# Recommender kernel on one core: order of the setup loads, of the active-edge flags, of table stores and of the last sums

## The chip, the cores and the metric

The kernel runs on one core of one Trainium2 chip. The metric is the device time in microseconds (us); lower is better. Engines are named as in the profile: PE (matrix products), PEld (weight loads), DVE (vector engine), ACT (scalar engine), POOL (GpSimd), SP (sync engine, here only a DMA queue). ACT and POOL issue DMAs too.

## What is computed

There are N = 62500 nodes with embeddings of 64 numbers and E = 125000 edges (src, dst).

```python
deg = segment_sum(ones(E), dst, N)
dis = where(deg > 0, rsqrt(maximum(deg, 1)), 0)
norm = dis[src] * dis[dst]
x = node_emb; out = x / 4
for _ in range(3):
    x = segment_sum(x[src] * norm[:, None], dst, N); out = out + x / 4
ce = cate_table[cate.T] * (cate.T != 0)[..., None]
cate_emb = layer_norm(ce.reshape(E, 320) @ Wc + bc)
cont_emb = layer_norm(batch_norm(cont.T) @ Wq + bq)
seq = layer_norm(relu(concat(cate_emb, cont_emb)) @ Wm + bm)
y = concat(out[src], out[dst], seq) @ Wf + bf
```

y is one number an edge. As y is linear in out, the kernel projects the nodes on the two halves of Wf first and runs the three graph layers on two numbers a node.

## The kernel before, in words

**Superblocks.** The edges are cut into NSB = 125 superblocks of 1000 edges, numbered 0 to 124 here. All engines walk through them in the same order, which `superblocks` (L85) writes out, and each engine's `body` is called once for each. A superblock has NKT = 50 steps `v`: five category columns times ten chunks of 125 table rows. In a plain step DVE (L1591; for the first chunk of a column ACT, L1028 and L1037) makes a one-hot of 1000 edges and PE multiplies it with the table chunk in two matmuls of 500 columns (L877). One-hots lie in a ring of 10, so DVE can be 10 steps ahead of PE. Other work of the superblock is put between at fixed steps: variances (L851), feature product (L842), last product (L857), and on ACT and DVE what belongs to them. DVE prepares the next superblock's categories at step 40 (L1535, the "shift").

**Gathered columns.** In early superblocks an entry `cats` names columns that need no one-hots: POOL gathers the edges' table rows by indirect DMA (`rows_of`, L587, one DMA for each of 8 tiles and column, indices in `slot_c`), one superblock ahead, and PE adds them with 8 small matmuls a column (L830).

**The graph in between.** Superblocks 0 to 11 count the degrees on PE (`graph=(0, r)`) while DVE packs edges into lists. Superblock 12 (`nodes=0`) reads the degrees on DVE (`degree_steps`, from L1490; one list entry a step from step 5). Superblock 13 has `flags=True` and gathers two columns: POOL stores `dis` to DRAM and, in `flag_gathers`, gathers `dis[src]` for the SLOTS = 160 list columns, one indirect DMA each; DVE computes `un = x * dis` and its maximum at steps 5 and 6. Superblock 15 (`scale=True`) makes the table of the first layer. Superblock 24 (`active=True`) waits for all 160 gathers, keeps the edges whose source has a non-zero `dis`, packs them in 31 entries of `active_steps` (one a step from step 5), and ends with `s_act`. POOL gathers the rows of the first layer's table only after `s_act`. Three superblocks for each layer follow (25 to 33); each has its 48 active tiles multiplied on PE (L806), with the weights scaled on ACT (L1017). In the third of them `node_steps` runs on DVE from step 34: read the sums, multiply by `dis`, take the maximum, add to the output, four empty steps, then scale and write the table `utab` (L1473 to L1476). POOL stores it (`store_table`, one DMA, waited for) and starts the next layer's gathers.

**Gathers of the output.** After the third layer POOL stores `out`, gathers `out[dst]` for the lists and scatters it into `yd_d` (L692), and then gathers `out[src]` for all 1000 columns into `ys`, in turns of 22 (L587, drained at L729). At its very end it loads `yd_d` back (L753).

**End.** When all superblocks are done, DVE adds `yd`, a constant and `ys` (L1670), multiplies two rows of the last layer norm (L1672) after ACT's logarithm and exponential (L1104, L1106), adds both (L1673), and SP stores y in one DMA (L560).

**Setup.** SP issues wc, bcb, the transposed table tabT, the continuous features (cont), then 20 small parameter loads (`par`, L478), then from L496 on what depends on computed data. ACT issues the category loads (L931), the edge ends (L934), the `slot_c` loads (L936, NSLOT = 32 superblocks in runs of 96 bytes), the four loads of w4 (L940), and then begins sums and squares of cont (L947, L951). PE makes the table product (L772) once tabT is there; DVE takes its maximum; POOL casts the categories (L578) and reduces the maximum over partitions (L580). DVE then works its list in program order: parameters, means (L1190), table scaling, splitting of cont into three parts, keys, constants, and L1277 after POOL's second reduction `call` (L582), which opens the superblocks. HEADS splits a transfer of 125 partitions into 112 and 13.

```python
HEADS = ((0, 112), (112, P))
def flag_gathers():
    pool.wait_ge(s_dis, 1)
    ...
    for t in range(SLOTS):
        if t == ROUND:
            reduce_max(0)
        if t == SLOTS - ROUND:
            pool.wait_ge(s_merged, 1)
        gather(flags[:, t:t + 1], dis_d, packed[:, 0, t:t + 1], s_flag)
    store_table(0)
```

## Time and profile before

| | |
|---|---|
| median of 3 runs | 3588.91 us (3588.86 to 3602.86) |
| the profiled execution's own time | 3606.98 us |
| its span | 3604.9 us |
| busy: PE, DVE, POOL, ACT | 3356.5, 3163.2, 2698.6, 2627.1 us |
| mean granted TensorE clock | 0.976 of full speed |

The profiled execution lasts 18.07 us longer than the median, and its time is 2.08 us more than its span. Times inside the profile count from the span's start. An engine's idle time before an instruction stands in square brackets with what ended it; idle time of an engine that is not the bound costs nothing.

### The profile page before, as it was taken

Reading aid. Unit: us, or ns where it says so; the run is one execution under the profiler, and the core shown is the slowest. Engines: PE = TensorE matmul, PEld = TensorE weight load, DVE = VectorE, ACT = ScalarE, POOL = GpSimd, SP = SyncE. Lnnn points to the kernel's source line nnn. Section 1 sums busy time; section 2 is a strip of 40 time slices with the busy share of each in tenths; the row PEclk is TensorE's granted clock in tenths of the full one; section 3 lists DMA queues with packets and bytes.
Section 4 is the critical chain, followed back from the end, with each engine's and each line's share of the span. In section 5 each row is a group of like instructions: output and inputs, shape, how many; then the busy total and the mean of one; then the engine's idle time right before and its main releaser. Section 6 shows DMA issues by size and latency. Waiting matters only on the chain.

```text
span 3604.9 us, 67592 instructions
## 1 busy us (share of the span) xinstructions
PE 3356.5 (93%) x16136; PEld 1673.1 (46%) x16136; DVE 3163.2 (88%) x7172; ACT 2627.1 (73%) x5523; POOL 2698.6 (75%) x2012
## 2 busy tenths in 40 slices
PE   1588889997998999999999999999999999999997
PEld 0354544443544544444444444444444444444443
DVE  4988798896787799999999999999999999999996
ACT  2453457775977888787777777787777777787876
POOL 0577687776765578888888888888888888888882
PEclk9998799998999999999999999999999999999998
DMA  7444332222222122222222222222222222222221
GB/s 155 121 106 110 92 80 56 55 54 56 35 43 46 32 68 51 58 49 61 48 59 51 55 55 52 58 48 61 46 60 49 57 53 54 57 50 60 46 61 27
DMA packets 113120, 219.54 MB, mean 61 GB/s; under 512 B 79987, under 2 KB 86051, under 8 KB 97002
## 3 DMA queue, kind: packets, MB, share of 16 engines
q1 hardware_dynamic: 42351, 197.60, 16.8%
q0 software_dynamic: 65840, 16.69, 8.0%
q10 hardware_dynamic: 4811, 3.89, 0.6%
q8 instruction: 48, 0.79, 0.1%
q14 instruction: 70, 0.57, 0.0%
HBM read 202.90 MB, written 13.04 MB: 60 GB/s over the span
## 4 chain that ended last, share of the span: by engine, by line
PE 77%; POOL 9%; DVE 6%; issue 4%; ACT 2%; ACTq 1%; DMA 1%; DVEq 0%
PE bank L877 59%; POOL sqj L587 7%; PE bank L857 5%; PE bank L851 5%; PE bank L806 3%; PE bank L842 2%; DVE wide L1591 1%; ACTq L936 1%; PE bank L821 1%; POOL wide L587 1%; ACT oh_lo L1017 1%; DVE top L1313 1%; PE bank L809 1%; POOL gath L587 1%; DVE keys L1316 0%
## 5 line engine op out<-in xcount | busy, mean ns | idle before, releaser
L877 PE MATMUL bank<-wide,T 125*128 125x500 f16 x11820 | 2714.0, 377 | 81.9 <-DVE wide L1591 71.9
L1591 DVE TENSOR_SCALAR wide<-wide 125x1000 f16<-125x1000 f16 x5334 | 2317.7, 477 | 225.2 <-PE bank L877 213.7
L877 PEld LDWEIGHTS bank<-wide,T 125*128 125x128 f16 x11820 | 1129.4, 99 | 1489.5 <-issue 170.2
L587 POOL DMA_INDIRECT gs<-out_d,slot_src x946 | 1315.5, 1391 | 282.9 <-issue 272.8
L1037 ACT ACTIVATE wide<-dist,one 125x1000 f16<-125x1000 f16 x576 | 646.9, 1123 | 67.7 <-PE bank L877 36.4
L1028 ACT ACTIVATE dist<-wide 125x1000 f16<-125x1000 f16 x576 | 590.6, 1025 | 10.4 <-DVE wide L1535 7.6
L974 ACT ACTIVATE wide<-bank,sc_i 64x500 f32<-64x500 f32 x250 | 165.6, 669 | 323.7 <-PE bank L877 323.7
L587 POOL DMA_INDIRECT wide<-T_d,slot_cate x224 | 300.3, 1341 | 122.9 <-issue 88.3
L993 ACT ACTIVATE wide<-wide,b,g 128x500 f32<-128x500 f32 x250 | 200.6, 802 | 170.6 <-DVE wide L1548 167.8
L587 POOL DMA_INDIRECT sqj<-dis_d,listmem x160 | 237.8, 1487 | 69.2 <-issue 66.6
L857 PEld LDWEIGHTS bank<-wm,wide 128*125 128x125 f32 x2000 | 264.4, 194 | 37.3 <-ACT wide L993 3.6
L851 PE MATMUL bank<-SQ,blockones 128*128 128x500 f32 x500 | 257.1, 595 | 12.7 <-ACT wide L986 9.6
L587 POOL DMA_INDIRECT gdst<-out_d,listmem x160 | 222.5, 1391 | 48.7 <-issue 48.7
L692 POOL DMA_INDIRECT yd_d<-gdst,listmem x160 | 222.1, 1388 | 48.8 <-issue 48.8
L857 PE MATMUL bank<-wm,wide 128*125 128x65 f32 x2000 | 255.4, 272 | 2.7 <-ACT wide L993 2.1
L587 POOL DMA_INDIRECT gath<-u_d,listmem x144 | 204.5, 1420 | 60.7 <-issue 43.0
L986 ACT ACTIVATE wide<-bank,eps 128x500 f32<-128x500 f32 x250 | 166.8, 667 | 104.1 <-PE bank L851 103.7
L1000 ACT ACTIVATE ZQ<-ZB 125x64 f32<-125x64 f32 x1000 | 239.1, 240 | 0.0
L980 ACT ACTIVATE SQ<-X 128x500 f32<-128x500 f32 x250 | 152.5, 611 | 112.3 <-DVE X L1539 112.1
L1539 DVE SCALAR_TENSOR_TENSOR X<-bank,sc_i,wide 64x500 f32<-64x500 f32 x250 | 181.5, 726 | 34.0 <-ACT wide L974 23.6
L1535 DVE TENSOR_SCALAR wide<-wide,pidx 125x5000 f16<-125x5000 f16 x125 | 193.4, 1548 | 1.1 <-issue 1.1
L1548 DVE TENSOR_TENSOR wide<-X,wide 128x500 f32<-128x500 f32 x250 | 166.7, 667 | 27.8 <-ACT wide L988 27.4
(229 smaller groups left out, 2230.7 us busy)
## 6 DMA issues: line engine op xcount, KB each, us to landing
wide<-cate_d SPq DMA_DIRECT2D x125, 1220.7 KB
nodemem<-in_node SPq DMA_DIRECT2D x50, 312.5 KB, 3.1
gs<-out_d,slot_src POOLq DMA_INDIRECT x946
wide<-cxp_d SPq DMA_DIRECT2D x750, 15.6 KB
cxp_d<-wide SPq DMA_DIRECT2D x6, 875.0 KB
wide<-T_d,slot_cate POOLq DMA_INDIRECT x224, 4.1
wide<-in_cont SPq DMA_DIRECT2D x1, 3500.0 KB
u_d<-nodemem POOLq DMA_DIRECT2D x3, 976.6 KB, 6.7
```

The source lines that it names most:

```text
L587: G.indirect_dma_start(out=out, out_offset=None, in_=table, in_offset=bass.IndirectOffsetOnAxis(index, 0)).then_inc(done, 16)
L692: G.indirect_dma_start(out=yd_d, out_offset=bass.IndirectOffsetOnAxis(packed[:, 2, t:t + 1], 0), in_=gdst[:, t:t + 1], in_offset=None, bou ...
L851: mm(psCV[:, 0:BLK], lhsT=blockones[:, :], rhs=SQ[b][:, :], start=True, stop=True).then_inc(t_V, 1)
L857: last = mm(psZ[0:P, t * (D + 1):(t + 1) * (D + 1)], lhsT=R[b][:, t * P:(t + 1) * P], rhs=wm[:, :], start=True, stop=True, skip_group_chec ...
L877: ins = mm(psA[q][b][:, 0:BLK], lhsT=T16[:, j, c, :], rhs=onehot[kt % RING][:, b * BLK:(b + 1) * BLK], start=kt == 0, stop=kt == count - 1 ...
L993: A(R[b], SD[b], ACT.Relu, scale=g12[:, :], bias=b12[:, :]).then_inc(t_R, 1)
L1000: last = A(ZQ[b][:, t, :], ZB[b][:, t, 0:D], ACT.Square, accum_out=var3[:, ds(i * TILES + (b * TB + t), 1)])
L1028: A(dist[k % 2][:, :], cate_b[q][:, c, :], ACT.Abs).then_inc(t_dist, 1)
L1037: A(onehot[0], dist[k % 2][:, :], ACT.Relu, scale=-1.0, bias=one[:, :]).then_inc(t_ohf, 1 + len(cats) if last else 1)
L1535: V.tensor_scalar(cate_b[q], cate_b[q], pidx[:, 0:1], None, ALU.subtract).then_inc(t_cm, 1)
L1539: V.scalar_tensor_tensor(X[q][b][0:D, :], psA[q][b][0:D, 0:BLK], sc_i[0:D, 0:1].bitcast(f32), lo_part[b], ALU.mult, ALU.add).then_inc(t_x, 1)
L1591: made = V.tensor_scalar(onehot[kt % RING], cate_b[q][:, c, :], float(P * jj), None, ALU.is_equal)
```

## The change

- The plan: superblock 13 no longer has gathered columns, and one plain superblock more lies between `scale` and `active`, so that `active` is superblock 25 and each layer one later; one plain superblock less follows. The total stays 125.
- The flags: DVE writes the indicator (degree above 0) into `un` as the first thing of superblock 12, and POOL stores and gathers that in place of `dis`. Before `un` is written again, DVE waits for that store at step 5.
- `active_steps` run two entries a step.
- In layers 1 and 2 the table is scaled before the output is added up, with three empty steps in front in place of the add and four.
- Tables, indicator and y are stored in two DMAs (HEADS).
- Setup: SP and ACT wait for tabT before cont and the categories; POOL loads `slot_c`, after the reduction of the maximum, in place of ACT.
- The end: POOL loads `yd` before the last long run of gathers; DVE adds `yd` and the constant to the layer norm's product, and adds `ys` last.

```diff
--- before.py
+++ after.py
...
     plan += [(1, [dict(cats=(2,), nodes=0)])]
-    plan += [(1, [dict(cats=(0, 1), flags=True)]), (1, [dict()]), (1, [dict(scale=True)])] + [(1, [dict()])] * 8
+    plan += [(1, [dict(flags=True)]), (1, [dict()]), (1, [dict(scale=True)])] + [(1, [dict()])] * 9
     plan += [(1, [dict(active=True)])]
...
         s_slots_s, s_gsfree = [sem(f"s_slots_ready{h}") for h in range(2)], [sem(f"s_turn_taken{h}") for h in range(2)]
-        s_dis, s_disst, s_merged = sem("dis_ready"), sem("dis_stored"), sem("lists_merged")
+        s_pos, s_disst, s_merged = sem("indicator_ready"), sem("dis_stored"), sem("lists_merged")
         s_flag, s_cnt2, s_call2, s_nr2, s_act = sem("flags_gathered"), sem("active_counted"), sem("active_reduced"), sem("active_rounds_ready"), sem("active_list_ready")
...
             sp.dma_start(tabT, tableT).then_inc(s_tabT, 16)
+            sp.wait_ge(s_tabT, 16)
             for a, b in HEADS:
...
             sp.wait_ge(s_y, 1)
-            sp.dma_start(y, ys).then_inc(s_out, 16)
-            sp.wait_ge(s_out, 16)
+            for a, b in HEADS:
+                sp.dma_start(y[a:b, :], ys[a:b, :]).then_inc(s_out, 16)
+            sp.wait_ge(s_out, 32)
...
             G.partition_all_reduce(tmax[:, 1:2], tmax[:, 0:1], 128, RMAX).then_inc(s_tall, 1)
+            for a, b in HEADS:
+                pool.dma_start(slot_c[a:b, :, :, :], cate_tiles[0:NSLOT, a:b, :].rearrange("s p (c t) -> p s c t", c=CATE)[:, :, CATE - len(CATS):CATE, :]).then_inc(s_slots, 16)
             pool.wait_ge(s_cmax, 1)
...
                 pool.wait_ge(s_utab, l + 1)
-                pool.dma_start(u_d[l].rearrange("(p h) k -> p h k", p=P), utab).then_inc(s_ust, 16)
-                pool.wait_ge(s_ust, 16 * (l + 1))
+                for a, b in HEADS:
+                    pool.dma_start(u_d[l].rearrange("(p h) k -> p h k", p=P)[a:b, :, :], utab[a:b, :, :]).then_inc(s_ust, 16)
+                pool.wait_ge(s_ust, 32 * (l + 1))
...
-                pool.wait_ge(s_dis, 1)
-                pool.dma_start(dis_d.rearrange("(p h) o -> p (h o)", p=P), dis[:, :]).then_inc(s_disst, 16)
-                pool.wait_ge(s_disst, 16)
+                pool.wait_ge(s_pos, 1)
+                for a, b in HEADS:
+                    pool.dma_start(dis_d.rearrange("(p h) o -> p (h o)", p=P)[a:b, :], un[a:b, 0, :]).then_inc(s_disst, 16)
+                pool.wait_ge(s_disst, 32)
                 for t in range(SLOTS):
...
                 take_slots(0, GS_FIRST + GS)
+                for h in range(2):
+                    pool.wait_ge(s_dsc[h], rounds * (16 * TOP))
+                    pool.sem_inc(s_own["pool"], 1)
+                pool.dma_start(yd, yd_d.rearrange("(p c) o -> p (c o)", p=P)).then_inc(s_ydl, 16)
                 pool.wait_ge(s_slots_s[1], 1)
...
                     pool.wait_ge(s_slots_s[h], GS_TURNS + 1)
-                    pool.wait_ge(s_dsc[h], rounds * (16 * TOP))
-                    pool.sem_inc(s_own["pool"], 1)
-                pool.dma_start(yd, yd_d.rearrange("(p c) o -> p (c o)", p=P)).then_inc(s_ydl, 16)
...
+            act.wait_ge(s_tabT, 16)
             for a, b in HEADS:
...
                     act.dma_start(ends[a:b, k, :], x[a:b, :]).then_inc(s_ends, 16)
-            for a, b in HEADS:
-                act.dma_start(slot_c[a:b, :, :, :], cate_tiles[0:NSLOT, a:b, :].rearrange("s p (c t) -> p s c t", c=CATE)[:, :, CATE - len(CATS):CATE, :]).then_inc(s_slots, 16)
             act.wait_ge(s_w4, 1)
...
                     if n:
-                        dve.wait_ge(s_ust, 16 * n)
+                        dve.wait_ge(s_ust, 32 * n)
                 add(scale)
...
                     dve.wait_ge(s_pass, 1)
+                    V.tensor_scalar(un[:, 0, :], acc[0][0:P, 0:HI], 0.0, None, ALU.is_gt).then_inc(s_pos, 1)
                     V.tensor_scalar(degm[:, :], acc[0][0:P, 0:HI], 1.0, None, ALU.max).then_inc(s_degm, 1)
...
-                def together():
-                    link(V.tensor_tensor(dis[:, :], dis[:, :], degm[:, :], ALU.mult))
-                    dve.sem_inc(s_dis, 1)
-                add(together)
+                add(lambda: link(V.tensor_tensor(dis[:, :], dis[:, :], degm[:, :], ALU.mult)))
                 add(lambda: merge(2, 4))
...
                     return [first, lambda: add_up().then_inc(s_outt, 1)]
-                return [first] + max_steps(xl) + [lambda: link(add_up())] + [lambda: None] * 4 + scale_steps(n)
+                return [first] + max_steps(xl) + [lambda: None] * 3 + scale_steps(n) + [lambda: link(add_up())]
...
                 if flags:
-                    steps = max_steps(xnode)
+                    steps = [lambda: dve.wait_ge(s_disst, 32)] + max_steps(xnode)
                 if scale:
...
                     first_step = AT_NODE_STEPS if nodes else 5
-                    if v >= first_step and v - first_step < len(steps):
-                        steps[v - first_step]()
-                    assert first_step + len(steps) <= NKT
+                    pace = 2 if active else 1
+                    for step_now in steps[pace * (v - first_step):pace * (v - first_step + 1)] if v >= first_step else ():
+                        step_now()
+                    assert first_step + -(-len(steps) // pace) <= NKT
                     if v == 40 and not last:
...
             dve.wait_ge(s_ydl, 16)
+            link(V.tensor_scalar(yd, yd, k0[:, 1:2], None, ALU.add))
+            dve.wait_ge(s_fs, 2)
+            link(V.tensor_tensor(num3[:, :], num3[:, :], var3[:, :], ALU.mult))
+            link(V.tensor_tensor(num3[:, :], num3[:, :], yd, ALU.add))
             for h in range(2):
...
                 dve.wait_ge(s_gsfree[h], GS_TURNS + h)
-            link(V.scalar_tensor_tensor(ys, yd, k0[:, 1:2], ys, ALU.add, ALU.add))
-            dve.wait_ge(s_fs, 2)
-            link(V.tensor_tensor(num3[:, :], num3[:, :], var3[:, :], ALU.mult))
             V.tensor_tensor(ys, ys, num3[:, :], ALU.add).then_inc(s_y, 1)
```

## Rows read from the trace of the kernel before

**Rows 1.** The page: the span, and busy time of the engines.

```profile
span 3604.9 us, 67592 instructions
...
PE 3356.5 (93%) x16136; PEld 1673.1 (46%) x16136; DVE 3163.2 (88%) x7172; ACT 2627.1 (73%) x5523; POOL 2698.6 (75%) x2012
```

**Rows 2.** Busy time by stretch: from:to length, PE, PEld, DVE, ACT, POOL, PEclk, DMA.

```profile
541.65:564.06 22.41, 20.34 (x111) 10.30 (x109) 19.14 (x40) 16.77 (x35) 17.26 (x14) 1.00 0.24 64
...
619.28:644.66 25.38, 25.38 (x124) 12.33 (x123) 22.94 (x53) 20.07 (x41) 21.11 (x14) 1.00 0.23 55
822.05:879.15 57.10, 32.60 (x126) 14.21 (x124) 35.60 (x114) 20.41 (x41) 36.89 (x30) 0.73 0.25 51
```

**Rows 3.** Timeline of superblock 24, PE, then DVE: start, length, instruction [idle before].

```profile
823.14 10.33 PE L877 MATMUL bank<-wide,T 125*128 125x500 f16 x48
850.92 3.51 PE L877 MATMUL bank<-wide,T 125*128 125x500 f16 x8 [17.45 <-DVE wide L1591]
...
850.08 0.33 DVE L1431 SCALAR_TENSOR_TENSOR sqj<-listmem,sqj 125x160 f32<-125x160 int32 x1 [20.39 <-DMA sqj<-dis_d,listmem]
```

**Rows 4.** Timeline of superblocks 12 and 13 and the last flag gather, DVE, then POOL.

```profile
517.83 0.68 DVE L1490 TENSOR_SCALAR degm<-bank 125x500 f32<-125x500 f32 x1 [0.64 <-PE bank L790]
...
549.20 1.20 DVE L1482 TENSOR_REDUCE umax<-un 125x1 f32<-125x1000 f32 x1
...
514.68 1.31 POOL L587 DMA_INDIRECT wide<-T_d,slot_cate  x1 [0.30 <-issue]
...
539.53 0.66 POOL L628 DMA_DIRECT2D dis_d<-dis  x1
542.84 1.44 POOL L587 DMA_INDIRECT sqj<-dis_d,listmem  x1 [2.65 <-DMA dis_d<-dis]
...
846.60 1.21 POOL L587 DMA_INDIRECT sqj<-dis_d,listmem  x1 [0.30 <-issue]
```

**Rows 5.** Timeline of the setup, by time; last, SP's DMA queue in 34 to 36 us.

```profile
3.87 44.80 ACTq L936 DMA_DIRECT2D slot_cate<-in_cate_tiles  x2
...
14.92 4.35 POOL L578 CAST wide<-wide 125x5000 f16<-125x5000 int32 x1 [10.31 <-DMA wide<-in_cate]
...
47.77 0.21 DVE L1138 TENSOR_REDUCE wsum<-bqr 1x1 f32<-1x64 f32 x1 [8.03 <-DMA bfb<-in_bf]
...
51.31 1.28 ACT L947 ACT_TABLE_LOAD   x1 [51.31 <-DMA w<-in_Wf]
...
62.59 0.17 DVE L1190 TENSOR_SCALAR bstat<-bank 125x8 f32<-125x8 f32 x1 [13.45 <-PE bank L779]
...
111.30 0.15 DVE L1277 TENSOR_SCALAR nround<-call 125x1 int32<-125x1 f32 x1
...
q1 hardware_dynamic: 49, 0.07, 42.4%
```

**Rows 6.** Timeline, POOL: the DMA that takes POOL longest for its 125 short runs.

```profile
1267.30 3.78 POOL L675 DMA_DIRECT2D dlast<-out_d  x1 [2.48 <-DMA out_d<-outn]
```

**Rows 7.** Timeline from the first layer's end to the second layer's first product.

```profile
1001.02 1.52 DVE L1535 TENSOR_SCALAR wide<-wide,pidx 125x5000 f16<-125x5000 f16 x1
...
1003.45 0.14 DVE L1144 TENSOR_SCALAR us_i<-umax 125x1 int32<-125x1 int32 x1
...
1009.86 0.71 POOL L597 DMA_DIRECT2D u_d<-nodemem  x1 [10.43 <-DVE nodemem L1476]
...
1023.67 0.60 PE L830 MATMUL bank<-ident,wide 125*128 125x125 f16 x8
...
1032.37 1.47 PE L806 MATMUL bank<-oh_hi,oh_lo 125*125 125x500 f16 x4 [2.58 <-ACT oh_lo L1017]
```

**Rows 8.** Timeline of the end: POOL's last drain, DVE's product, SP's store of y.

```profile
3544.91 0.20 POOL L729 COPY keys<-gs 125x22 f32<-125x22 f32 x1 [1.42 <-DMA gs<-out_d,slot_src]
...
3595.82 1.20 DVE L1672 TENSOR_TENSOR num<-num,var 125x1000 f32<-125x1000 f32 x1 [0.78 <-ACT var L1106]
...
3598.28 0.27 SPq L560 DMA_DIRECT2D out_y<-keys  x1
```

## The prediction, made before the changed kernel ran

> **What bounds the kernel now.** I read the page's busy shares first, then busy time by stretch, cut at the starts of DVE's shift (step 40 of each superblock), then the timeline where a stretch is longer than a plain one. PE is busy 3356.5 of 3604.9 us [rows 1], and a plain superblock is 25.38 us with PE busy for all of it [rows 2]. So PE sets the pace, and the change can win only where PE waits: about 250 us, in the setup, in superblocks 0 to 12, at 24, between the layers and at the end. The reader should see in [rows 2] that the stretch with superblock 24 takes 57.10 us, with PE busy for 32.60 at a granted clock of 0.73.
>
> **Superblock 24 (gain 20.4).** DVE stands for 20.39 us at its first active step for the last flag gather, and PE, which lives on DVE's one-hots, has its own 17.45 us gap behind that [rows 3]. After the change two things move. First, the gathers start sooner. POOL is now free for them at 514.68 (16 gathers for superblock 13 stand there now), but the indicator is ready at 517.83 + 0.68 = 518.5; two store issues of 0.66 and the landing of 2.65 give 522.5 against 542.84 [rows 4]. At the 17th gather POOL waits for the maximum, ready now at 549.20 + 1.20 = 550.4 and then about 1 us later (indicator, extra step); it gets there at 522.5 + 16 x 1.6 = 548.1, 1.31 + 0.30 being a gather and the gap ahead of it [rows 4], so 3 us are given back and the last gather starts about 17 us sooner, near 830 instead of 846.60. Second, the reader comes later: DVE reaches the active step at 850.08 - 20.39 = 829.7 now, and then one plain superblock (25.38) and the longer superblock 13 (6, below) later, near 861. The wait is over by some 28 us, so it goes whole. What is late next is DVE itself: its busy time in this stretch is 35.60 against 22.94 in a plain one, 12.7 us of active steps. I keep them at today's price: 57.10 - 20.39 = 36.7 us for this superblock. Two steps at a time pack the same DVE work into half the steps; the total stays, the ring of 10 runs dry sooner and is refilled sooner, and I cost that at nothing, within 2 us either way. The 16 table-row gathers of the next superblock (16 x 1.6 = 26 us) still fit between the count and `s_act`.
>
> **Superblock 13 (cost 6), 12 (cost 0.7).** Two columns return to one-hots: 20 chunks, 40 matmuls. 48 take 10.33 us [rows 3], so 8.6 us; two columns of eight small matmuls at 0.60 go [rows 7], 1.2. That is 7.4 us of PE, of which its idle time in the stretch, 22.41 - 20.34 = 2.1 us [rows 2], can take part: 6. DVE (19.14 busy) and ACT have room. In 12, which DVE bounds, the indicator adds one instruction of 0.68 [rows 4].
>
> **Setup (gain 10, bounds 4 and 15).** ACT's queue is held for 44.80 us by the `slot_c` loads, so w4 and then ACT's sums begin only at 51.31; the means come at 62.59 and DVE works from there without a break worth naming to L1277 at 111.30 and the first products [rows 5]. SP's large loads are over by about 34 us: 0.07 MB are left for its queue at 34 to 36 [rows 5]. After the change cont and the categories start behind the landing of tabT, 0.3 MB. I estimate the delay at 3.5 us, the issue and landing of the 0.25 MB `dis` store, 0.66 + 2.65 [rows 4], and a little: cont lands near 37.5, and ACT starts 13.8 us sooner. But DVE also needs the parameters in front of the means; they land at 47.77, 13.5 us behind cont, in a mix with the `slot_c` runs [rows 5]. Moved with cont they land at 51.3, and the means, which need some 1.2 us of centring behind them, come near 52.5, 10 us sooner. If the `slot_c` runs now disturb the parameters less, it is 13.8 or a little more; if cont is slowed by the categories that now start with it, 4. I take 10, the bound by the row nearest to it. The categories, which land at 14.92 today, will share the queues with cont and land near 32; cast and maximum then follow by 38, before the means: hidden.
>
> `slot_c` on POOL has no row of its own. It is 4000 runs of 96 bytes. By the indicator-like store, 0.66 us for 125 rows [rows 4], it would take 21 us; by `dlast`, 3.78 us for 125 runs of 4 bytes [rows 6], 121 us. It begins near 38, and POOL is next needed for `call`, just before L1277 at 111.30 - 10 = 101. So it is hidden up to about 62 us. I take 21 to 40, the plain store being nearer in kind. The Trainium skill (SBUF — State Buffer, "Summary: rules for kernel authors") speaks against this move: a load issued by GpSimd under vector work should go by ACT's or SP's queue, since writing its descriptors is starved by some vector modes. No row here shows such a load in the setup.
>
> **Layers 1 and 2 (gain 1.2 each, 2.4).** The scale comes two steps sooner, in front of the shift (1.52 us at 1001.02 [rows 7]) and without the add (1.2, as the products in [rows 8]): with a one-hot or two it starts about 3.3 us before today's 1003.45, and the shift and a bias, now inside, take back 1.9. The table is ready 1.4 us sooner than 1009.86; the second store issue costs 0.7 and the smaller parts may save as much, or nothing. PE's gap of 2.58 us in front of the first product [rows 7] shrinks by 1.2. Bounds: -1 and +5 for each, the latter if the granted clock no longer falls there.
>
> **The end (gain 1.8).** Between ACT's exponential and y there were two DVE additions or products of 1.20 us; now three: +1.2. SP's store of y takes from 3598.28 to the end of the span, 6.6 us [rows 1, 8]. A DMA in parts of 112 and 13 rows should spread better over the 16 DMA engines: about 3 us less (bounds 0 and 4.5). By the Trainium skill (DMA: Bandwidth & Descriptors, "Why a DMA increments its semaphore by 16 and not by 1") a transfer of 125 rows on SP runs on 5 engines, 112 on 16 and 13 on 13. By its 27 GiB/s an engine 0.5 MB would take 3.4 us on 5 and 1.1 on 16, a gain of 2.3, as an estimate. POOL's last drain is at 3544.91 and needed 50 us later [rows 8]; with one superblock less behind the layers this slack falls to about 26 us, still cover. If it were gone, each us would count.
>
> **The sum:** 20.4 + 10 + 2.4 + 1.8 - 6 - 0.7 = 27.9 us. Against the profiled execution's own 3606.98 that makes 3579.1; it had 18.07 us more than the median, which I put down to stretches at half clock in the graph part, so against 3588.91 it makes 3561.0.
>
> **Rivals.**
> (a) *POOL's `slot_c` load becomes the bound of the setup: slower.* Place: `call` behind it on POOL, then L1277. Each run at 3.78 / 125 = 30 ns makes 121 us [rows 6], until 159; L1277 comes 48 us later than now in place of 10 sooner: 3588.9 + 48 - 17.9 = 3619. It costs from 62 us of issue on and makes the kernel slower than before from about 90 us, 23 ns a run. For it: the only odd row of POOL; against: all 125-row stores cost a fifth of that. Chance 0.07. 
> (c) *Flags no gain*: something else holds DVE at the active step, as POOL's other waits (up to several us without a releaser); 3588.9 - 7.5 = 3581. Against: 28 us of margin. Chance 0.06.
> (d) *More is won*: no half clock around the shorter gaps, in superblock 25 (PE ran at 0.73 in [rows 2]) and the layers, and setup at 14: 3561 - 4 - 8 = 3549. Chance 0.16.
> (e) *Slack at the end is not enough* or the granted clock falls more often: 10 to 14 us more, as one of the three runs was 13.9 above the others; 3575. Chance 0.05.
> The forecast itself: 0.5.
>
> **How the numbers follow.** A measurement of this kernel can tell about 0.5% from no change, so faster means under 3571.0. Forecast and (d), and two thirds of (b), lie there: 0.5 + 0.16 + 0.11 = 0.77; same: the rest of (b), (c), (e) and a little of (a): 0.18; slower 0.05. Range: from 3545, (d) with some more at the end, to 3577, (b) and (e); (a), (c) and the far ends lie outside.
>
> **What would show it.** Right: DVE's idle time at L1431 near 0 and that superblock near 37 us; ACT's table load near 38 and the means near 52; superblocks 12 and 13 longer by 6 to 7 together; the first flag gather 20 us sooner against the end of superblock 11; PE's gap before L806 near 1.4; y's store near 3.6 us. Wrong: POOL's second reduction late behind L580's loads; a new wait at L1190; ys drained after DVE's product; a stretch of superblock 25 above 45 us.

## The result, and the profile after

The changed kernel takes 3562.03 us (median of 5 runs, 3554.58 to 3571.47) beside 3595.5 us for the kernel before in the same comparison (5 runs, 3588.86 to 3602.86): a ratio of 0.9908, 95% interval 0.9881 to 0.9936. That is 33.5 us less, in absolute time 1 us from the forecast. The forecast was reckoned from 3588.91; against 3595.5 its 27.9 us would have made 3567.6.

The page of the changed kernel, for [rows 1]:

```profile
span 3553.4 us, 67653 instructions
...
PE 3334.3 (94%) x16160; PEld 1659.8 (47%) x16160; DVE 3175.0 (89%) x7192; ACT 2628.9 (74%) x5527; POOL 2697.3 (76%) x2002
```

Busy time by stretch of the changed kernel, columns as in [rows 2]: superblock 13, and the active superblock, now 25.

```profile
512.18:537.88 25.70, 25.25 (x128) 12.47 (x127) 24.30 (x54) 20.37 (x42) 21.47 (x15) 1.00 0.22 54
820.59:860.28 39.69, 31.13 (x124) 13.15 (x122) 35.83 (x114) 20.66 (x42) 20.23 (x17) 0.83 0.19 48
```

Cut at DVE's shifts, the two profiled spans differ by 51.5 us, 3604.9 against 3553.4. The stretches are counted by the shift that ends them:

| stretch | before | after | difference |
|---|---|---|---|
| start to the first shift | 113.57 | 102.35 | -11.2 |
| first shift to 541.65, now 512.18 | 428.08 | 409.83 | -18.3 |
| superblocks 13 to 15 | 77.63 | 80.12 | +2.5 |
| 8 plain ones, now 9 | 202.77 | 228.29 | +25.5 |
| active superblock | 57.10 | 39.69 | -17.4 |
| nine stretches of the layers | 384.04 | 378.93 | -5.1 |
| the rest, one plain one less | 2341.71 | 2314.19 | -27.5 |

The second line is mostly no work of the change, as the last experiment bears out. The profile before had two long stretches there: 295.32 to 335.90, 40.58 us at a granted clock of 0.79, and another of 43.6 us at 0.69, where the same superblocks take about 34 after the change. The profile after has none of 36 us or more. Without the 16.1 us by which these two are longer, the spans differ by 35, close to the medians.

In the third line superblocks 13 and 14 take 5.4 us more, and superblock 15 takes 2.9 less (31.90 and 29.02). The latter is no part of the gain: over all profiles superblock 15 takes from 28.45 to 31.93 us, with the change and without it.

**Setup.** Timeline of the changed kernel, for [rows 5]:

```profile
40.08 1.04 ACT L953 ACTIVATE sqj<-wide 125x1000 f32<-125x1000 f32 x1 [26.91 <-DMA wide<-in_cont]
40.32 4.35 POOL L580 CAST wide<-wide 125x5000 f16<-125x5000 int32 x1 [35.70 <-DMA wide<-in_cate]
46.07 0.21 DVE L1144 TENSOR_REDUCE wsum<-bqr 1x1 f32<-1x64 f32 x1 [22.12 <-DMA bfb<-in_bf]
50.06 0.17 DVE L1196 TENSOR_SCALAR bstat<-bank 125x8 f32<-125x8 f32 x1 [2.62 <-PE bank L786]
50.34 0.38 POOL L582 PARTITION_ALL_REDUCE tmax<-tmax  x1 [5.67 <-issue]
50.60 3.83 POOL L584 DMA_DIRECT2D slot_cate<-in_cate_tiles  x2
51.31 2.86 DVE L1205 TENSOR_SCALAR listmem<-listmem,sc_i 125x3200 f32<-125x3200 f32 x1
```

ACT starts on cont as it lands, at 40.08, and the means are there at 50.06 in place of 62.59. Three things are late together now: cont, the parameters (46.07), and POOL's reduction of the maximum (50.34), for which DVE's scaling of the table waits. The reduction stands behind POOL's cast of the categories, which land only now, at 40.32, and it starts 5.67 us after that cast, for which the profile names no cause. The slot load takes POOL 3.83 us. The means are 12.5 us sooner and the first shift 11.2: DVE's scaling starts 1.25 us behind the means, 0.95 before, and takes 2.86 us, 1.89 before.

**Flags.** POOL, timeline of the changed kernel, for [rows 4] and [rows 3]: store, first gather, last gather, and the count's reduction.

```profile
488.19 1.15 POOL L634 DMA_DIRECT2D dis_d<-un  x2 [1.77 <-DVE un L1496]
495.69 1.30 POOL L591 DMA_INDIRECT sqj<-dis_d,listmem  x1 [6.35 <-DMA dis_d<-un]
...
798.98 1.30 POOL L591 DMA_INDIRECT sqj<-dis_d,listmem  x1 [0.30 <-issue]
...
829.65 0.64 POOL L653 PARTITION_ALL_REDUCE cnt<-cnt  x1 [27.93 <-DVE cnt L1440]
```

The wait has turned round: POOL is through with the gathers and stands 27.93 us for DVE, which no longer waits for POOL. The last gather has landed at 802.56, and DVE comes to its active step at 828.19, 25.6 us later. Counted from the shift of superblock 11 (510.94 before, 480.44 now), the last gather starts 17.1 us sooner than before and DVE comes 29.0 us later than it came to its wait. What PE still loses there is DVE's own work, seen as gaps in the same superblock, the largest ahead of this:

```profile
843.20 3.98 PE L884 MATMUL bank<-wide,T 125*128 125x500 f16 x8 [2.56 <-DVE wide L1595]
```

**Layers.** PE's gap ahead of layer 2's first product is 1.46 us, 2.58 before [rows 7]:

```profile
1015.88 1.03 PE L813 MATMUL bank<-oh_hi,oh_lo 125*125 125x500 f16 x4 [1.46 <-ACT oh_lo L1023]
```

Two stretches by windows tell where most of the gain lies, the one with this product and the one ahead of it. First the kernel before:

```profile
1001.02:1029.44 28.42, 24.16 (x112) 10.76 (x110) 25.57 (x60) 15.29 (x35) 11.19 (x9) 0.94 0.32 84
1029.44:1077.84 48.40, 44.68 (x194) 23.47 (x193) 36.52 (x83) 42.40 (x136) 39.88 (x28) 0.93 0.18 31
```

Then the changed one:

```profile
982.12:1012.34 30.22, 24.81 (x109) 10.53 (x107) 27.30 (x57) 16.14 (x39) 14.77 (x13) 0.89 0.30 80
1012.34:1057.30 44.96, 42.30 (x195) 22.36 (x194) 35.88 (x83) 41.48 (x133) 37.33 (x26) 1.00 0.20 33
```

The first is longer by 1.8 us and the second shorter by 3.4: with the shorter gap the granted clock stays at 1.00 instead of falling to 0.93, and PE's busy time for the same products falls from 44.68 to 42.30 us. So of 3.4 us, 2.4 is the clock's and 1.0 the gap's. In the stretch ahead the clock is a little lower than before, 0.89 against 0.94, and both together take 75.18 us in place of 76.82; the same two of layer 3 take 74.93 in place of 77.70.

**End.** The changed kernel, for [rows 8]: ACT's logarithm, DVE's three operations, the two stores, and SP's queue from 3540 us on.

```profile
3543.96 1.13 ACT L1110 ACTIVATE var<-var,eps 125x1000 f32<-125x1000 f32 x1
...
3546.26 1.20 DVE L1674 TENSOR_TENSOR num<-num,var 125x1000 f32<-125x1000 f32 x1 [1.49 <-ACT var L1112]
3547.49 1.20 DVE L1675 TENSOR_TENSOR num<-num,keys 125x1000 f32<-125x1000 f32 x1
3548.72 1.20 DVE L1679 TENSOR_TENSOR keys<-keys,num 125x1000 f32<-125x1000 f32 x1
3549.95 0.77 SPq L562 DMA_DIRECT2D out_y<-keys  x2
```

```profile
q1 hardware_dynamic: 154, 0.50, 11.4%
```

From the logarithm to the store it is 5.99 us (4.76 before, 3593.52 to 3598.28), and from the store to the span's end 3.5 (6.6 before). The gain is 1.9 us. POOL's last drain is at 3527.78, some 21 us ahead of the sum that needs it.

### The profile page after: what moved, and what is told of

It is laid out like the page before. It is cut to its first block, busy times and chain, and to the rows that moved or that the text cites. A ratio compares the mean times of both kernels' runs of the same rounds, so it can differ in the third digit from the quotient of the medians.

```text
span 3553.4 us, 67653 instructions
## 1 busy us (share of the span) xinstructions
PE 3334.3 (94%) x16160; PEld 1659.8 (47%) x16160; DVE 3175.0 (89%) x7192; ACT 2628.9 (74%) x5527; POOL 2697.3 (76%) x2002
## 4 chain that ended last, share of the span: by engine, by line
PE 86%; DVE 8%; issue 2%; ACT 2%; DMA 1%; POOL 0%; DVEq 0%; ACTq 0%; SPq 0%; POOLq 0%
PE bank L884 68%; PE bank L864 6%; PE bank L858 6%; PE bank L813 3%; PE bank L849 2%; DVE wide L1595 2%; PE bank L828 1%; DMA wide<-in_cate 1%; DVE top L1319 1%; ACT oh_lo L1023 1%; DVE X L1543 1%; PE bank L816 1%; DVE keys L1322 1%; DVE oh_lo L1344 1%; PE bank L837 0%
## 5 line engine op out<-in xcount | busy, mean ns | idle before, releaser
L1034 ACT ACTIVATE dist<-wide 125x1000 f16<-125x1000 f16 x578 | 592.6, 1025 | 10.4 <-DVE wide L1539 7.6
L591 POOL DMA_INDIRECT wide<-T_d,slot_cate x208 | 281.6, 1354 | 98.3 <-issue 84.3
L1552 DVE TENSOR_TENSOR wide<-X,wide 128x500 f32<-128x500 f32 x250 | 166.7, 667 | 24.3 <-ACT wide L994 23.3
```

What stands on the lines that cost most here:

```text
L591: G.indirect_dma_start(out=out, out_offset=None, in_=table, in_offset=bass.IndirectOffsetOnAxis(index, 0)).then_inc(done, 16)
L1034: A(dist[k % 2][:, :], cate_b[q][:, c, :], ACT.Abs).then_inc(t_dist, 1)
```

## The experiments

Ten kernels were built from the one before or from the changed one; the changed kernel itself was run once more. Those timed together share the runs of the kernel before: 3601.87 us (31 runs) for the first four, 3599.2 (19) for the next four, 3595.24 (17) for the last three.

### The four parts alone

**e1_setup**: before, with the setup's part.

```diff
             sp.dma_start(tabT, tableT).then_inc(s_tabT, 16)
+            sp.wait_ge(s_tabT, 16)
...
             G.partition_all_reduce(tmax[:, 1:2], tmax[:, 0:1], 128, RMAX).then_inc(s_tall, 1)
+            for a, b in HEADS:
+                pool.dma_start(slot_c[a:b, :, :, :], ...).then_inc(s_slots, 16)
...
+            act.wait_ge(s_tabT, 16)
...
-            for a, b in HEADS:
-                act.dma_start(slot_c[a:b, :, :, :], ...).then_inc(s_slots, 16)
```

> The kernel before with the setup part alone (SP and ACT wait for tabT, slot loads on POOL). If the setup wins what the trace after shows, DVE's first shift starts near 102.4 in place of 113.6 us, the superblocks behind are as before, DVE's wait in superblock 24 stays near 20 us, and the time falls by 11 us (ratio 0.997). If instead the setup's gain is taken back later (POOL's row gathers were the bound of superblocks 0 to 12 and do not start sooner), the shift of superblock 11 is less than 11 us sooner than in the kernel before, apart from stretches at a lower granted clock.

Measured: 3588.99 us, ratio 0.9959 (0.993 to 0.9988). The first shift is at 102.64 us, as in the changed kernel, the means at 50.29, the slot load takes POOL 3.73 us, and the active superblock still takes 58.6. The shift of superblock 11 is at 497.68, 13.3 us sooner than in the kernel before, and both profiles have two stretches of 40 us or more ahead of it. The setup's gain is its own and is kept.

**e2_flags**: before, with the plan's part and the indicator, the active steps one at a time.

```diff
-    plan += [(1, [dict(cats=(0, 1), flags=True)]), (1, [dict()]), (1, [dict(scale=True)])] + [(1, [dict()])] * 8
+    plan += [(1, [dict(flags=True)]), (1, [dict()]), (1, [dict(scale=True)])] + [(1, [dict()])] * 9
...
-                pool.wait_ge(s_dis, 1)
+                pool.wait_ge(s_pos, 1)
...
+                    V.tensor_scalar(un[:, 0, :], acc[0][0:P, 0:HI], 0.0, None, ALU.is_gt).then_inc(s_pos, 1)
...
-                    steps = max_steps(xnode)
+                    steps = [lambda: dve.wait_ge(s_disst, 32)] + max_steps(xnode)
```

> The kernel before with the flags part alone (indicator gathered, no gathered columns in superblock 13, active superblock one later). My theory: DVE's 20.4 us wait at its first active step is gone, the active superblock takes 37 to 40 us in place of 57, superblocks 12 and 13 cost 6 us more, sum 11 to 14 us less than before. Rival (the graph stretches 0 to 12 gained their 18 us by the change and not by the clock): here superblocks 0 to 12 would be short too.

Measured: 3577.48 us, ratio 0.9942 (0.9922 to 0.9962). Superblocks 13 and 14 take 25.3 and 25.4 us, 22.4 and 23.3 before: 4.9 more. The active superblock takes 36.70 us, exactly the prediction's figure for it, while the changed kernel needs 39.69. Expected were 11 to 14 us; by the medians it is 24.4, by the interval 14 to 28, and by the two terms of the profile 20.4 less 4.9, 15.5. As the rival has it, the stretch from the first shift to that of superblock 12 is short here too, 406.95 us: this profile doesn't refute it, and the runs further down take it up.

```profile
829.71:866.41 36.70, 29.22 (x124) 13.20 (x122) 34.92 (x114) 20.39 (x41) 20.97 (x17) 0.86 0.20 52
```

**e3_layers**: before, with tables in two stores and the scale ahead of the add.

```diff
-                return [first] + max_steps(xl) + [lambda: link(add_up())] + [lambda: None] * 4 + scale_steps(n)
+                return [first] + max_steps(xl) + [lambda: None] * 3 + scale_steps(n) + [lambda: link(add_up())]
```

> The kernel before with tables in two parts and the scale before the add in layers 1 and 2. Theory: from the shift of superblock 24 to that of 33 (384.0 us in the kernel before, 378.9 after the whole change) about 380; the table store takes 1 us less from issue to the first gather, PE's gap before the first product of layers 2 and 3 falls from 2.6 to about 1.5. Rival: those 5 us come from elsewhere (the clock or a quieter POOL), and it stays near 384.

Measured: 3593.24 us, ratio 0.9986 (0.9964 to 1.0007); by the times alone it can't be told from no change. In the profile the nine stretches of the layers take 377.2 us (873.96 to 1251.20), 6.8 less than before, and the stretch with layer 2's first product takes 44.95 us at a clock of 1.00. From the store of a table to the first gather behind it POOL now takes 5.6 and 6.2 us in layers 1 and 2, 7.0 and 7.2 before. The gain is this part's own: over all thirteen profiles the nine stretches take 377.2 to 379.0 us in the seven kernels and runs with this part and 383.8 to 390.4 in the six without it.

What the gap does to the clock can be read from the same profiles. With this part PE's longest gap ahead of the first products of layers 2 and 3 is 1.46 or 1.47 us, and the clock is 1.00 all through the stretch, in all 14 cases. Without it the gap is 2.37 us or more in ten of 12 cases, and 1.34 and 1.46 close together in one; in all eleven the clock falls. The twelfth is layer 3 of e1_setup, which lacks this part but happens to have the short gap, and there the clock stays up:

```profile
1156.54:1202.12 45.58, 42.06 (x194) 22.27 (x193) 35.63 (x84) 42.05 (x135) 37.36 (x27) 1.00 0.21 32
...
1160.70 1.03 PE L809 MATMUL bank<-oh_hi,oh_lo 125*125 125x500 f16 x4 [1.47 <-ACT oh_lo L1019]
```

Two of the twelve gaps without this part are 9.6 us long (layer 2 of e1_setup, layer 3 of e11_plan_only, below): there the issue of the table's store took POOL 3.3 us in place of 0.7, and it is 13.8 and 14.4 us to the first gather. None of the 14 cases with two stores has this; why it happens is open.

**e4_end**: before, with y in two stores, `yd` loaded early and the other order of sums.

```diff
-            sp.dma_start(y, ys).then_inc(s_out, 16)
+            for a, b in HEADS:
+                sp.dma_start(y[a:b, :], ys[a:b, :]).then_inc(s_out, 16)
...
+            link(V.tensor_scalar(yd, yd, k0[:, 1:2], None, ALU.add))
+            dve.wait_ge(s_fs, 2)
+            link(V.tensor_tensor(num3[:, :], num3[:, :], var3[:, :], ALU.mult))
+            link(V.tensor_tensor(num3[:, :], num3[:, :], yd, ALU.add))
```

> The kernel before with the end part alone (yd loaded early, other order of the sums, y stored in two). Theory: from ACT's last logarithm to y's store 1.2 us more, from y's store to the end of the span 3.2 us less (6.6 to 3.4), net 2 us less, which the times can't tell from nothing. Rival: the early load of yd in POOL's stream delays its gathers, seen as POOL's last drain later than 3544.9 by more than 2 us.

Measured: 3594.96 us, ratio 0.9991 (0.9969 to 1.0013). Its profile is 3612.3 us long, but with three slow stretches in the graph part (39.6, 43.6, 42.2). At the end it shows 6.00 us from the logarithm to the store (3602.76 to 3608.76) and 3.5 to the end of the span: +1.2 and -3.1, as in the changed kernel. POOL's last drain is at 3564.06, some 10 us later against the layers' end than before: what the rival said does happen, and 43 us of slack hide it.

### What of the flags part was needed

**e5_indicator_only** (e2_flags without the edit of the plan) and **e11_plan_only** (the edit of the plan without the indicator):

> The kernel before, gathering the indicator in place of dis, but with superblock 13's gathered columns and the active superblock where they were. The 16 gathers for superblock 13 then still stand ahead of the flags on POOL (they end at 539.5 in the kernel before, 21 us after the indicator is ready). Theory (the earlier indicator alone wins nothing while POOL is busy, the freed POOL and the later reader do): DVE's wait in superblock 24 stays at 18 to 20 us, the time within 0.1% of before apart from the clock. Rival (the indicator itself is what counts): the wait falls to a few us.

> The kernel before with the plan's part alone: superblock 13 without gathered columns and one plain superblock more ahead of the active one; the flags are still gathered from dis. In the kernel before dis is ready at 529.24 + 0.66 = 529.9 us, and POOL comes to its store at 539.53 because 16 category gathers stand in front. Theory (the wait goes by the plan alone): the store starts near 530, the first flag gather near 533, the last one near 838; DVE reaches its active step near 861, some 22 us later, so it does not wait and the superblock takes 36.7 us. The ratio is that of the flags part as a whole, 0.994 within 0.002. Rival (the indicator is needed as well, since the gathers in sixteens with the maximum between them run later than so reckoned): DVE waits 5 us or more at the active step, the superblock takes 42 us or more and the ratio is 0.996 or above.

Measured: 3599.91 us, ratio 1.0 (0.9974 to 1.0026) with the indicator alone; 3577.15, ratio 0.995 (0.9933 to 0.9967), with the plan alone. DVE at its active step, in the one and in the other:

```profile
839.58 0.33 DVE L1432 SCALAR_TENSOR_TENSOR sqj<-listmem,sqj 125x160 f32<-125x160 int32 x1 [23.57 <-DMA sqj<-dis_d,listmem]
```

```profile
839.51 0.32 DVE L1431 SCALAR_TENSOR_TENSOR sqj<-listmem,sqj 125x160 f32<-125x160 int32 x1
```

POOL in the second, the store of dis and the last flag gather:

```profile
512.58 0.74 POOL L628 DMA_DIRECT2D dis_d<-dis  x1 [8.68 <-DVEq L1507]
...
832.86 2.03 POOL L587 DMA_INDIRECT sqj<-dis_d,listmem  x1 [0.30 <-issue]
```

The wait with the indicator alone, 23.57 us, is even above the 18 to 20 expected. The first flag gather comes 31.9 us behind the shift of superblock 11 before (542.84 - 510.94), 33.4 with the indicator alone, 22.7 with the plan alone and 15.3 in the changed kernel. With the category gathers left in front, an earlier flag value is of no use, as POOL isn't there to store it. With the plan alone POOL waits 8.68 us for dis, and still is in time: the last gather is issued by 834.89 and has landed at 837.15, and DVE comes at 839.51. The plan brings the whole gain. The indicator on top of it buys room (25.6 us in place of 2.4), no time.

The room of 2.4 us is far from the 22 expected, and the reason changes what the run says. Counted from the shift of superblock 11, the last gather starts at 335.7 us in the kernel before, at 336.7 with the indicator alone and at 339.4 with the plan alone. With the plan alone the first one does start 9 us sooner than before, but the 160 gathers then take POOL 251.6 us together, 237.8 before; why is open. DVE comes to its active step at 318.8, 316.7 and 346.1. So the plan's edit did not bring the flags sooner at all; it made the reader come 27.3 us later, against a wait of 20.4. The edit does two things, it clears the category gathers away and puts a superblock ahead of the reader. No run takes them apart, but by these rows the second removed the wait. By an estimate from them, the superblock alone would do: the reader at 318.8 + 25.4 = 344.2, the last gather at 335.7 and landed 3.5 us later. Superblock 13 could then keep its gathered columns.

### Pairs, slot load, order of the loads

**e7_one_a_step** (4 runs): changed, with the active steps one at a time.

```diff
-                    pace = 2 if active else 1
-                    for step_now in steps[pace * (v - first_step):pace * (v - first_step + 1)] if v >= first_step else ():
-                        step_now()
+                    if v >= first_step and v - first_step < len(steps):
+                        steps[v - first_step]()
```

> The whole change, but with one active step a superblock step, as before. In the run with the flags part alone this superblock took 36.7 us, in the changed kernel 39.7. Theory: two a step cost those 3 us, since DVE's extra work is bunched and PE runs dry and at half clock for longer; here 36.7 again. Rival (the 3 us come from POOL's and ACT's work or the clock): it stays near 39.7.

Measured: 3558.38 us, ratio 0.9875 (0.983 to 0.9919). Its active superblock:

```profile
832.32:868.98 36.66, 29.20 (x124) 13.20 (x122) 34.86 (x115) 20.39 (x41) 20.88 (x17) 0.86 0.20 52
```

With pairs it is 39.69, 39.72, 37.85 and 38.05 us in the four profiles that have them, without 36.70, 36.66, 36.61 and 37.23. So the pairs cost 2.0 us on the mean, 3.0 in the changed kernel itself. DVE does about the same work (34.86 against 35.83) in fewer places. PE's idle time there is 8.6 us with pairs and 7.5 without them (39.69 less 31.13, 36.66 less 29.20), so the gaps cost 1.1 of the 3.0. The other 1.9 is PE's busy time for the same products, at a granted clock of 0.83 against 0.86. The two superblocks of 37.85 and 38.05 us have pairs too and idle for 9.0 and 9.1 us, but their clock is 0.91.

**e6_slots_on_act**: changed, with the slot load back on ACT's queue behind the edge ends.

```diff
-                pool.dma_start(slot_c[a:b, :, :, :], ...).then_inc(s_slots, 16)
...
+                act.dma_start(slot_c[a:b, :, :, :], ...).then_inc(s_slots, 16)
```

> The whole change, but with the slot loads back on ACT's queue, behind the edge ends. Theory: ACT's queue is held again by some 40 us of issue, so its table load comes near 50 instead of 12 us and its first sum 10 us later than in the changed kernel, the first shift near 113 in place of 102.4; the time 10 us above the changed kernel. Rival (the wait for tabT alone made the setup faster, cont was what ACT waited for): the first shift within 3 us of 102.4.

Measured: 3578.83 us, ratio 0.9943 (0.992 to 0.9967). Its timeline:

```profile
45.20 0.21 DVE L1144 TENSOR_REDUCE wsum<-bqr 1x1 f32<-1x64 f32 x1 [21.27 <-DMA bfb<-in_bf]
...
49.90 1.28 ACT L953 ACT_TABLE_LOAD   x1 [49.90 <-DMA w<-in_Wf]
61.18 0.17 DVE L1196 TENSOR_SCALAR bstat<-bank 125x8 f32<-125x8 f32 x1 [14.61 <-PE bank L784]
```

The parameters land no later than in the changed kernel (45.20 and 46.07), but ACT starts at 49.90, the means come at 61.18 and the first shift at 112.17. By the ratios that is about 12 us above the changed kernel, where 10 were expected. Of the setup's 11.2 us the slot load's move brings 9.8, and all the waits for tabT 1.4, as they count with the slot load still on ACT's queue. What they are worth once it is on POOL's was not run; with them cont and the categories land near 40, and the kernel before had the categories at 14.92 and little of cont left at 34, so they may even cost something there.

**e8_cont_first**: changed, with cont, parameters and categories in this order on SP's queue, the edge ends on ACT behind cont, the maximum's reduction ahead of the cast, and the old order of sums at the end.

```diff
             for a, b in HEADS:
+                sp.dma_start(cate_i[a:b, :], cate[a:b, :]).then_inc(s_cate, 16)
...
-            pool.wait_ge(s_cate, 32)
-            G.tensor_copy(cate_h, cate_i).then_inc(s_cateh, 1)
...
             G.partition_all_reduce(tmax[:, 1:2], tmax[:, 0:1], 128, RMAX).then_inc(s_tall, 1)
+            pool.wait_ge(s_cate, 32)
+            G.tensor_copy(cate_h, cate_i).then_inc(s_cateh, 1)
```

> The whole change with the old order of the last sums, and another order of loads: after tabT, SP issues cont, the parameters and then the categories on its one queue, ACT issues the edge ends only once cont has landed, and POOL reduces the maximum before it casts the categories. Theory (in the changed kernel the setup is bound by cont's landing at 40.1 us, delayed by the categories' traffic): cont lands near 24 us, the means come near 40 in place of 50, and the first shift near 92 to 95 in place of 102.4, unless the cast of the categories (they land near 38, and the features can be split only behind it) binds first; end 1.2 us shorter. Rival (the DMA engines are slow on the parameters' small pieces whatever the order): parameters land near 46 again, and nothing is won.

Measured: 3549.78 us (4 runs), ratio 0.9854 (0.9809 to 0.9898). Its timeline:

```profile
32.62 0.21 DVE L1143 TENSOR_REDUCE wsum<-bqr 1x1 f32<-1x64 f32 x1 [8.55 <-DMA bfb<-in_bf]
41.88 0.17 DVE L1195 TENSOR_SCALAR bstat<-bank 125x8 f32<-125x8 f32 x1 [7.89 <-PE bank L788]
44.51 4.42 POOL L584 CAST wide<-wide 125x5000 f16<-125x5000 int32 x1 [21.01 <-DMA wide<-in_cate]
44.75 5.85 DVE L1205 CAST T<-listmem 125x3200 f16<-125x3200 f32 x1
```

The means come 8.2 us sooner than in the changed kernel, the first shift (96.91) 5.4. That misses the 92 to 95 us expected; ACT has cont only at 28.72, not at 24, while the rival is out, as the parameters are there at 32.62. What is lost between the means and the shift stands in the last two rows: DVE's cast of the table now runs beside POOL's cast of the categories and takes 5.85 us, ending 1.7 us behind it; in the changed kernel it has the time to itself and takes 1.85. DVE's scaling, ahead of POOL's slot load now, gives 1.0 of these 4.0 us back (1.89 us, not 2.86). The interval of the ratio overlaps that of the changed kernel. From the logarithm to the store of y it is 4.75 us again (3562.16 to 3566.91), and 3.5 from there to the end: y in two parts with the old sums has both.

**e10_both**: e8_cont_first with the active steps one at a time, so with the old order of the last sums too; and **e12_changed_again**, the changed kernel beside it.

> The changed kernel with two of its choices undone or replaced together: the active steps run one a superblock step, and the setup loads stand in one queue, cont before the parameters before the categories, with the edge ends on ACT behind cont. Theory (the two gains lie in different places and add): the active superblock takes 36.7 us in place of 39.7 and DVE's first shift stands near 97 us in place of 102.4, together 8 to 8.5 us less than the changed kernel of the same call, a ratio of about 0.983 with a changed kernel at 0.991. Rival (the setup gain is given back by a wait in the graph part, for instance for the edge ends or the category store): the first shift is at 97 but superblock 0 or 1 is longer by 3 to 5 us, and the ratio is 0.986 or above.

> The changed kernel as it is, beside the runs of the same call, to see how often its graph part holds stretches at half clock. Theory (their number varies from run to run and has nothing to do with the change): the median is 0.991 within 0.003 of the kernel before, and the profile holds between 0 and 3 stretches of 36 us or more among superblocks 1 to 11, other starts being within 1 us of the first profile once these are taken out. Rival (the change removed them): none again, and the stretch from the first shift to that of superblock 12 is 410 us within 2, as in the first profile.

Measured: 3555.75 us (6 runs), ratio 0.989 (0.9861 to 0.9919), for the first; 3563.7 (6 runs), ratio 0.9911 (0.9888 to 0.9935), for the second. The first shift of e10_both is at 96.67 and its active superblock takes 37.23: 5.7 and 2.5 us less than e12_changed_again (102.32, 39.72). The old order of the last sums, which the expectation left out, makes 1.2 more, and the medians differ by 8.0. The expectation's ratio of 0.983 was a slip of arithmetic, since 8 us are 0.0022, and 0.991 less that is 0.989, as measured. So the rival's ratio, 0.986 or above, came true without its cause: superblocks 0 and 1 take 22.1 and 28.8 us, in the changed kernel 22.1 and 28.7, and nothing is given back there. The intervals of the two kernels overlap; it is the profiles that show each term.

The changed kernel's second profile does hold slow stretches:

```profile
218.02:258.78 40.76, 36.44 (x172) 21.41 (x172) 29.69 (x82) 16.07 (x36) 24.60 (x20) 0.75 0.34 89
422.37:462.87 40.50, 35.27 (x177) 21.45 (x178) 29.06 (x82) 15.88 (x36) 25.50 (x21) 0.83 0.36 93
```

From the first shift to superblock 12's it takes 427.1 us, against 409.8 in the first profile, and from there to the end 3042.0 against 3041.2. These two stretches carry 12.7 of the 17.3 us; the other 4.6 is spread in small parts, so the graph part doesn't repeat within 1 us even without them. Stretches of 36 us or more in superblocks 1 to 11, over all profiles: without the flags part 2, 2, 3, 3, 1 (before, e1, e3, e4, e5); with the plan's part 0, 0, 0, 2, 3, 1, 0, 2 (changed, e2, e6, e7, e8, e11, e10, e12). The bar of 36 us is close to two that it leaves out, 35.7 us at a clock of 0.81 in e6 and e10. The same kernel had none and two, so the first pair of profiles doesn't show that the change removed them. The plan's edit leaves superblocks 0 to 11 as they are, so it offers no way to do so; whether they come a little more rarely with the change can't be settled by counts this small.

## Why the prediction was right, step by step

| term | predicted | profiles |
|---|---|---|
| active superblock | -20.4 | -17.4 |
| superblocks 12, 13 and 14 | +6.7 | +5.4 in 13 and 14 (45.7 to 51.1); 12 is 1.0 longer, within its spread of 30.5 to 32.5 over all profiles |
| setup | -10 | -11.2 |
| layers | -2.4 | -5.1 |
| end | -1.8 | -1.9 |
| sum | -27.9 | -30.2 |

- **Bound and signs.** PE's waits were the only place where the change could win, and all five terms have the forecast sign. The measured sum leaves 3.3 us of the medians' 33.5 open; the interval of the ratio alone spans 20 us, so no cause need be sought. In the pair of profiles, 35 us apart without the two long stretches, the rest lies in superblock 15 and in small parts of the graph.
- **Superblock 24.** The wait went whole, over by 25.6 us where the prediction has "some 28 us", and the last gather starts 17.1 us sooner where it has about 17. What failed is "I cost that at nothing, within 2 us either way": the pairs cost 3.0 in this kernel, shown by e7 (1.2 to 3.1 for the four profiles with pairs against e7). The flags' start came 16.6 us sooner, not 20, since the landing behind the store took 6.35 us, where 2.65 was taken from [rows 4]; SP's queue moves 0.74 MB in that time, and none in the case of [rows 4]. It made no difference, and the 3 us to be given back at the maximum were not lost: POOL stands there for 0.5 us. So the 17 came out by two misses. The prediction built on two reasons, sooner gathers and a later reader; e11 shows that the second is enough, as there the last gather is no sooner.
- **Superblock 13.** Near in size; it is split over 13 (+3.3) and 14 (+2.1), as one-hots are made ahead.
- **Setup.** The size was right, the way to it only in part. cont landed at 40.1, not 37.5, and the parameters at 46.1, not 51.3; the means at 50.06, not 52.5. Two misses set each other off, which is luck: ACT started its sums 2.6 us later than estimated (its table load is at 11.89, not near 38, as it no longer stands behind the slot load), and the parameters, meant to be last, came 5.2 us sooner, so that the means followed from ACT's sums. e6 shows that ACT's queue, once free of the slot load, was the matter; the order of the loads brought 1.4. New in the way is the maximum behind the cast (50.34), which the prediction had "follow by 38" and hidden: the categories landed at 40.3, not near 32, and DVE waits for it some 0.3 us. And "21 to 40" for the slot load was far too high: 3.83 us for 4000 runs of 96 bytes, about what `dlast` takes for 125 runs of 4 bytes [rows 6]. The time per run on POOL can't be read from either row; rival (a), 48 us later, rested on such a division and is dead by a factor of 30. By the Trainium skill (SBUF — State Buffer, "Summary: rules for kernel authors") POOL's writing of descriptors is starved under some modes of DVE's work. No run has this load without DVE beside it, so whether its 3.7 to 3.8 us hold such a wait stays open. What the profiles show is the other side: DVE's scaling takes 2.75 to 2.86 us in the four that have the slot load beside it (changed, e12, e1, e7) and 1.89 in the nine that don't.
- **Layers.** The mechanism was right and the size too small: 2.5 us a layer in place of 1.2, since the granted clock no longer falls behind the shorter gap, the case kept for the upper bound. PE's gap shrank by 1.1 us, where 1.2 was forecast. Rival (d) had this part right. The two stores, counted there as paying for themselves at the most, save 1.0 to 1.4 us to the first gather.
- **End.** Right in both parts, +1.2 and -3.1. The Trainium skill's account (DMA: Bandwidth & Descriptors, "Why a DMA increments its semaphore by 16 and not by 1") led to an estimate of 2.3; the trace agrees with its direction and shows 3.1, in e4 and in the changed kernel.
- **The base.** That 18.07 us of the profiled run over its median lay in slow stretches of the graph part fits the 16.1 us found there, but isn't shown, as no execution at the median was profiled. And the median of three runs was 6.6 us below that of five, which set off 5.6 us of gain that the sum lacked. The time came out within 1 us by this, not by the terms.

## What to carry to other kernels

When a wait goes, it matters what ended it: data that came sooner, a queue that was free to fetch it, or a reader that came later. Here the sooner data alone was worth nothing, and the edit that frees the queue and delays the reader was worth all of it; by its rows it was the delay, as the last fetch came no sooner. So try each alone, and look at both ends of the wait. Price a transfer of many short runs by the queue that issues it: the same load held ACT's queue for 35 to 45 us and POOL's for 4. And work packed closer on an engine that is already the bound of its stretch adds to the idle time of the one it feeds, and can cost that one its clock.

## What the runs showed of the hardware

- The 0.38 MB slot load, 4000 runs of 96 bytes, held ACT's queue for 44.80 us [rows 5] (35.46 us in e6) and POOL's for 3.83. In the first 60 us ACT's queue shows 4811 packets in the kernel before, and 782 in the changed one without this load; POOL's queue moves it in 144 packets, landed 8.6 and 10.4 us after issue. On ACT's queue it ran beside cont and the categories, on POOL's behind them, but that is not all of it: from 36 to 48 us, with both over and 1.36 MB on SP's queue, ACT's queue moved 0.41 MB in 2286 packets in the kernel before; from 50 to 64 us in the changed one SP's queue moved 1.42 MB beside POOL's.
- DVE's cast of 125x3200 from f32 to f16 took 1.85 us alone and 5.85 beside POOL's cast of 125x5000 (4.42 us, 4.35 elsewhere): DVE lost 4 us, POOL 0.1, twice alike (e8, e10). DVE's ended 1.7 us behind POOL's, nearly its whole time alone.
- y in parts of 112 and 13 rows moved at some 300 GB/s once it ran, 3.5 us from issue to the end of the span; in one of 125 rows at some 100 GB/s, 6.6 us.
- With PE's gap ahead of a layer's first product at 1.5 us, the granted clock of that stretch of 45 us was 1.00, in 15 of 15 cases; with a gap of 2.4 to 2.6 us it was 0.93, in eight of eight.
- The stretches of 36 us or more in the graph part, at 0.69 to 0.87, come and go from run to run of one kernel and cost 3 to 10 us each; two profiles of one kernel hold none and two.
